# Three blocks of a routed-FFN and attention kernel closed without GpSimd's drain

## The chip, the cores and the metric

The kernel runs on 1 core of one Trainium2 chip. The metric is the device time of one execution in microseconds (us). Five engines work side by side: TensorE (PE, with its weight loads PEld), VectorE (DVE), ScalarE (ACT), GpSimd (POOL) and SyncE (SP), which only issues transfers. Each has its own stream of instructions and meets the others on semaphores.

## The reference

`x` is 16 sequences of 512 tokens of width 256, in 32-bit floats. Three residual steps follow each other:

```python
x = x + 0.5 * ffn(layernorm(x))       # softmax gate over 256 logits, argmax % 8 picks one of
                                      # 8 experts: relu(x @ We[e] + be[e]) * largest probability
x = x + attention(layernorm(x))       # 16 heads of 16, low-rank k and v, a rotary part of 32
                                      # shared by the heads, causal softmax, output projection
x = x + 0.5 * ffn(layernorm(x))       # the same weights as the first
```

## The kernel before

The program is written as four blocks in a row. A small one (line 1425) makes two identity matrices. Then `ffn_phase` (line 52) runs as `f1` from the input to the internal DRAM tensor `x1`, `attention_phase` (line 660) from `x1` to `x2`, and `ffn_phase` again as `f2` from `x2` to the output. Each phase opens one block (line 193 for both FFN phases, line 807 for attention) and gives each of the five engines one function. Inside a block the engines meet only on the semaphores that the code names. At the end of a block all five meet at a barrier, and no engine enters the next block before all have left this one.

**An FFN phase** first goes over 16 groups of 512 tokens: SP loads them (`load_x`, line 197), the gate picks each token's expert, and GpSimd scatters every row into the DRAM tensor `routed` by expert with 64 indirect DMAs (`scatter`, line 251). Then it goes over 71 tiles of 128 rows: SP and ACT load a tile, PE transposes it (line 596) and multiplies it by its expert's weights (line 604), DVE and ACT finish it (lines 507, 514, 339, 523), and GpSimd writes it back to the tokens' places with one indirect DMA per tile (line 278). GpSimd's last instructions wait until all these writes have landed (lines 282 and 283):

```python
                for k in range(SHORT):
                    pool.wait_ge(y_stored[k], 16 * len(range(k, N, SHORT)))
```

**The attention phase** goes over 16 sequences with an order written out by hand. Its start is a short chain for sequence 0: SP loads `x` (line 810), DVE takes the statistics (lines 975, 981), GpSimd the inverse deviation (lines 904, 906), DVE normalises (line 989), PE projects. Beside it GpSimd makes the causal mask (lines 896 to 899), which releases the first PE work (line 1385). In the sequences GpSimd issues 192 transfers of the rotary rows (line 938) and masks the probabilities (line 929); its last instruction there is such a mask. SP stores each sequence (line 856), and its last instruction waits until all stores have landed.

**The end of a block** is made by the library, not by a line of the kernel. In the built program it holds, for the blocks of before: a DRAIN on ACT, PE, DVE and SP that itself adds one to a gathering semaphore; a DRAIN on GpSimd; then GpSimd waits until the gathering semaphore is at 4 and sets the releasing semaphore; the other four wait for that one. The profile books all of this on the line that opens the block (L193, L807, L1425), as sequencer instructions (POOLq, SPq and so on).

Of the kernel before, what the change touches and what calls it, by code (L numbers as in the profile page):

```python
# [51 lines left out]
def ffn_phase(nc, name, psum, const, x_in, x_out, routed, w, weights=None, load_next=None):  # L52
# [15 lines left out]
    with ctx:  # L68
# [121 lines left out]
            row = eng.value_load(at_i[j:j + 1, 0:1], min_val=0, max_val=spare)  # L190
            eng.dma_start(srow[:, j % RING, :], routed[bass.ds(row, P), :]).then_inc(srow_loaded[j % RING], 16)

        with nc.Block() as block:  # L193
            @block.sync
            def _(sp):
                def load_x(n):
# [455 lines left out]
def attention_phase(nc, psum, const, x_in, x_out, w, scratch):  # L652
# [11 lines left out]
    with ctx:  # L664
# [139 lines left out]
            bank, before = pj(b, u)  # L804
            eng.wait_ge(pj_free[bank], before + 1)

        with nc.Block() as block:  # L807
            @block.sync
            def _(sp):
                sp.dma_start(x[:], xv[0]).then_inc(x_loaded, 16)  # L810
# [601 lines left out]
def build(nc, a, rope_table, out):  # L1412
    N = a["x"].shape[0]
    x1 = nc.dram_tensor("x1", [N, D], F32, kind="Internal").ap()
    x2 = nc.dram_tensor("x2", [N, D], F32, kind="Internal").ap()
    routed = nc.dram_tensor("routed", [E * (N + P) + P, ROW], F32, kind="Internal").ap()
    scratch = {k: nc.dram_tensor(f"scratch_{k}", [N // T, D, 2, T], F16, kind="Internal").ap()
               for k in ("q", "k_hi", "k_lo")}
    scratch["nmax"] = nc.dram_tensor("scratch_nmax", [N // T, NG, GH * T], F16, kind="Internal").ap()
    with ExitStack() as ctx:  # L1420
        psum = [ctx.enter_context(nc.psum_tensor(f"bank{i}", [P, 512], F32)) for i in range(8)]
        ident = ctx.enter_context(nc.sbuf_tensor("ident", [P, P], F32))
        identb = ctx.enter_context(nc.sbuf_tensor("identb", [P, P], BF16))
        made = ctx.enter_context(nc.semaphore("ident_made"))
        with nc.Block() as block:  # L1425
            @block.gpsimd
            def _(pool):
                nc.gpsimd.memset(ident[:], 0.0)
                nc.gpsimd.memset(identb[:], 0.0).then_inc(made, 1)
                pool.wait_ge(made, 1)  # L1430
                for m in (ident, identb):
                    nc.gpsimd.affine_select(out=m[:], in_=m[:], compare_op=ALU.not_equal, fill=1.0,
                                            base=0, pattern=[[-1, P]], channel_multiplier=1)
        const = {"ident": ident, "identb": identb}
        ffn, attention = ffn_weights(nc, ctx), attention_weights(nc, ctx)
        ffn_phase(nc, "f1", psum, const, a["x"], x1, routed, ffn, weights=a,
                  load_next=lambda sp: load_attention_weights(sp, attention, a, rope_table))
        attention_phase(nc, psum, const, x1, x2, attention, scratch)
        ffn_phase(nc, "f2", psum, const, x2, out, routed, ffn)
# [30 lines left out]
```

## Time and profile before

| | us |
|---|---|
| median of 3 runs | 1418.41 |
| lowest and highest of them | 1414.36, 1423.06 |
| profiled execution, its own time | 1412.12 |
| its span, first to last instruction | 1410.1 |
| mean granted TensorE clock | 0.945 of 2.4 GHz |

In the profiled execution `f1` ends at 251 us and attention starts at 257 us; attention ends and `f2` starts at 1163 us. PE is busy for 86% of the span, DVE for 75%, ACT for 54%, GpSimd for 50%. The span leaves out about 2 us of the device time that lie before the first and behind the last instruction.

### The profile page before, as it was taken

Reading aid. Unit: us, or ns where it says so; the run is one execution under the profiler, and the core shown is the slowest. Engines: PE = TensorE matmul, PEld = TensorE weight load, DVE = VectorE, ACT = ScalarE, POOL = GpSimd, SP = SyncE. Lnnn points to the kernel's source line nnn. Section 1 sums busy time; section 2 is a strip of 40 time slices with the busy share of each in tenths; the row PEclk is TensorE's granted clock in tenths of the full one; section 3 lists DMA queues with packets and bytes.
Section 4 is the critical chain, followed back from the end, with each engine's and each line's share of the span. In section 5 each row is a group of like instructions: output and inputs, shape, how many; then the busy total and the mean of one; then the engine's idle time right before and its main releaser. Section 6 shows DMA issues by size and latency. Waiting matters only on the chain. (4 is left out here: it accounts for less than half of the span.)

```text
span 1410.1 us, 27864 instructions
## 1 busy us (share of the span) xinstructions
PE 1208.4 (86%) x7802; PEld 746.9 (53%) x7802; DVE 1052.5 (75%) x4314; ACT 764.0 (54%) x1698; POOL 698.0 (50%) x1115
## 2 busy tenths in 40 slices
PE   5674897379999999999999999999999964774994
PEld 4563675225555555555555555555555534663773
DVE  5776797258887887887887887888887716874895
ACT  4674565115555555555565565565565525782663
POOL 2666577233543543543543544544544313664775
PEclk9887899579999999999999999999999997997998
DMA  9423564075556556556556556556645317224562
GB/s 309 135 85 126 165 197 148 31 184 154 139 135 164 150 137 162 154 136 159 156 136 177 139 136 157 159 136 154 163 121 154 81 46 250 85 81 148 171 199 95
DMA packets 150663, 204.92 MB, mean 145 GB/s; under 512 B 19737, under 2 KB 125616, under 8 KB 150384
## 3 DMA queue, kind: packets, MB, share of 16 engines
q1 hardware_dynamic: 119312, 116.31, 27.0%
q0 software_dynamic: 28320, 84.18, 23.8%
q10 hardware_dynamic: 2880, 2.66, 0.7%
q8 instruction: 65, 1.06, 0.3%
q14 instruction: 86, 0.70, 0.2%
HBM read 82.70 MB, written 71.86 MB: 110 GB/s over the span
## 5 line engine op out<-in xcount | busy, mean ns | idle before, releaser
L1209 ACT ACTIVATE at_probs<-bank 128x512 f32<-128x512 f32 (+1 forms) x768 | 389.6, 526 | 349.8 <-PE bank L1326 349.2
L1041 DVE CUSTOM_DVE_ANT_0 at_masked<-bank,at_causal 128x128 bf16<-128x128 f32 (+3 forms) x1024 | 460.8, 482 | 101.0 <-PE bank L1310 97.4
L929 POOL TENSOR_SCALAR_AFFINE_SELECT at_probs<-at_probs 128x256 f32<-128x256 f32 x512 | 202.5, 420 | 435.7 <-ACT at_probs L1209 434.2
L1324 PE MATMUL bank<-at_qs,at_ks_hi 97*128 97x512 f16 (+3 forms) x1024 | 309.4, 302 | 6.0 <-ACT at_probs L1209 2.5
L1326 PE MATMUL bank<-at_qs,at_ks_lo 96*128 96x512 f16 (+3 forms) x1024 | 281.2, 300 | 0.0
L1310 PE MATMUL bank<-at_ks_hi,at_qs 96*128 96x128 f16 (+3 forms) x1024 | 265.2, 301 | 6.3 <-DVE at_nmax L1041 5.2
L604 PE MATMUL bank<-ffn_we,f_sxT 128*128 x568 | 156.9, 400 | 10.3 <-issue 7.1
L1324 PEld LDWEIGHTS bank<-at_qs,at_ks_hi 97*128 97x128 f16 x1024 | 99.0, 97 | 114.9 <-issue 48.8
L1340 PE MATMUL bank<-at_probs,at_v 128*32 128x512 f32 (+3 forms) x2048 | 152.6, 439 | 2.4 <-POOL at_probs L929 1.4
L1326 PEld LDWEIGHTS bank<-at_qs,at_ks_lo 96*128 96x128 f16 x1024 | 100.7, 98 | 93.8 <-issue 47.6
L251 POOL DMA_INDIRECT routed<-f_rows,f_row_i x128 | 123.9, 968 | 51.6 <-issue 32.4
L1310 PEld LDWEIGHTS bank<-at_ks_hi,at_qs 96*128 96x128 f16 x1024 | 99.4, 98 | 81.6 <-DVE at_nmax L1041 16.2
L561 PE MATMUL bank<-ffn_wg,f_xT 128*128 128x256 f32 x512 | 123.1, 396 | 0.0
L604 PEld LDWEIGHTS bank<-ffn_we,f_sxT 128*128 128x128 f32 x568 | 98.1, 193 | 35.0 <-issue 25.2
L1340 PEld LDWEIGHTS bank<-at_probs,at_v 128*32 128x32 f32 x2048 | 63.1, 110 | 94.7 <-issue 83.8
L549 PE MATMUL bank<-ident,f_xn 128*128 128x128 f32 x256 | 43.1, 323 | 78.7 <-ACT f_xn L295 76.5
L561 PEld LDWEIGHTS bank<-ffn_wg,f_xT 128*128 128x128 f32 x512 | 100.7, 202 | 13.6
L339 ACT ACTIVATE f_act_out<-f_pre,f_srow 128x256 f32<-128x256 f32 x142 | 72.2, 508 | 48.1 <-DVE f_pre L514 46.6
L1051 DVE STREAM_TRANSPOSE at_o_T<-bank 128x512 f32<-128x512 f32 x64 | 45.3, 707 | 70.3 <-PE bank L1340 68.5
L278 POOL DMA_INDIRECT x<-f_y,f_to_i x71 | 72.6, 1023 | 39.1 <-DVE f_y L523 22.9
L278 POOL DMA_INDIRECT out<-f_y,f_to_i x71 | 72.5, 1022 | 38.3 <-DVE f_y L523 23.2
L596 PE MATMUL bank<-ident,f_sxn 128*128 128x128 f32 x284 | 56.6, 284 | 37.2 <-DVE f_sxn L507 37.1
(128 smaller groups left out, 1907.4 us busy)
## 6 DMA issues: line engine op xcount, KB each, us to landing
f_srow<-routed SPq DMA_DIRECT2D x130, 130.0 KB, 2.4
at_qs<-at_rot_q POOLq DMA_DIRECT2D x64, 256.0 KB, 3.2
at_ks_hi<-at_rot_k_hi POOLq DMA_DIRECT2D x64, 256.0 KB, 4.5
at_ks_lo<-at_rot_k_lo POOLq DMA_DIRECT2D x64, 256.0 KB, 5.3
f_rows<-in_x SPq DMA_DIRECT2D x16, 512.0 KB, 9.4
at_x<-x SPq DMA_DIRECT2D x16, 512.0 KB, 4.8
scratch_k_hi<-at_k_hi SPq DMA_DIRECT2D x32, 256.0 KB, 3.3
scratch_k_lo<-at_k_lo SPq DMA_DIRECT2D x32, 256.0 KB, 3.3
```

The lines of the kernel that those rows point to most:

```text
L251: nc.gpsimd.indirect_dma_start(out=routed, out_offset=bass.IndirectOffsetOnAxis(ap=row_i[:, n, t:t + 1], axis=0), in_=rows[:, n, t, :], in ...
L278: nc.gpsimd.indirect_dma_start(out=x_out, out_offset=bass.IndirectOffsetOnAxis(ap=to_i[:, j % SHORT:j % SHORT + 1], axis=0), in_=y[:, j % ...
L339: nc.scalar.activation(act_out[:, j % SHORT, :], pre[:, j % SHORT, :], ACT.Relu, scale=srow[:, j % RING, D + 2:D + 3]).then_inc(act_ready, 1)
L561: last = nc.tensor.matmul(out, xT[:, n % 2, c, t * P:(t + 1) * P], wg[:, c, :], start=c == 0, stop=c == DC - 1)
L604: last = nc.tensor.matmul(product_ps[j % SHORT][:, 0:D], sxT[:, j % SHORT, c, :], we[:, c, bass.ds(column, D)], start=c == 0, stop=c == DC ...
L929: nc.gpsimd.affine_select(out=tiles, in_=tiles, compare_op=ALU.is_ge, fill=0.0, base=0, pattern=[[0, 2], [1, P]], channel_multiplier=-1).t ...
L1041: last = nc.vector.tensor_tensor_reduce(masked[:, (p - (p > 2)) % 2, at:at + n], bank[:, at:at + n], causal[:, T - n:T], 1.0, MASKED, ALU. ...
L1209: nc.scalar.activation(probs[:, g % 2, hq, at:at + n], SC[(s + j) % 2][:, 0:n], ACT.Exp, scale=SCALE).then_inc(probs_ready, 1)
L1310: last = nc.tensor.matmul(out[:, at:at + n], qs[0:KC, slot, i * P:(i + 1) * P], ks_hi[0:KC, slot, 0:n], start=True, stop=True)
L1324: nc.tensor.matmul(bank[:, at:at + n], ks_hi[:, slot, keys], qs[:, slot, kt * P:T], start=True, stop=False)
L1326: last = nc.tensor.matmul(bank[:, at:at + n], ks_lo[:, slot, keys], qs[0:KC, slot, kt * P:T], start=False, stop=True)
L1340: last = nc.tensor.matmul(O[32 * hq:32 * hq + 32, kt * P:T], v[:, b % 2, kt, GH * g + hq, :], probs[:, g % 2, hq, K_OFF[kt]:K_OFF[kt] + K_ ...
```

## The change

Both places that open a block in the two phase functions pass one more argument. As `ffn_phase` is called twice, three blocks are affected; the small block of line 1425 keeps its form.

```diff
@@ ffn_phase @@
-        with nc.Block() as block:
+        with nc.Block(no_gpsimd_drain=True) as block:
             @block.sync
@@ attention_phase @@
-        with nc.Block() as block:
+        with nc.Block(no_gpsimd_drain=True) as block:
             @block.sync
```

No instruction of the phases themselves moves: every engine has the same ones in the same order. Only the three block ends differ. There ACT, PE, DVE and SP now have a DRAIN without a semaphore and behind it a semaphore instruction of its own that adds one to the gathering semaphore (one instruction more on each of these four engines). GpSimd has no DRAIN any more: it goes straight to its wait for the gathering semaphore, then sets the releasing one as before.

## Rows read from the trace of the kernel before

**Rows 1.** The page's head and its part 1, busy time by engine.
```profile
span 1410.1 us, 27864 instructions
PE 1208.4 (86%) x7802; PEld 746.9 (53%) x7802; DVE 1052.5 (75%) x4314; ACT 764.0 (54%) x1698; POOL 698.0 (50%) x1115
```
**Rows 2.** Line L193, both FFN block ends: ns min/median/max, first and last start us.
```profile
L193 POOLq EVENT_SEMAPHORE  x4: 17/17/17, 256.8 to 1410.0; - x4
L193 SPq DRAIN  x2: 122/122/123, 232.7 to 1385.5; - x2
L193 PEldq DRAIN  x2: 1027/1027/1027, 240.0 to 1393.2; - x2
L193 ACTq DRAIN  x2: 537/538/538, 242.6 to 1395.7; - x2
L193 DVEq DRAIN  x2: 519/522/524, 245.5 to 1398.7; - x2
L193 POOLq DRAIN  x2: 5862/5866/5869, 250.9 to 1404.0; - x2
```
**Rows 3.** Timeline from f1 into attention: start us, us, engine, instruction, idle before.
```profile
256.98 0.38 SPq L810 DMA_DIRECT2D at_x<-x  x1
256.99 0.10 POOL L896 MEMSET at_power<- 128x4 f32 x1 [7.59 <-POOLq L193]
256.99 1.28 ACT L1165 ACT_TABLE_LOAD   x1 [13.90 <-PEq L193]
261.70 1.40 DVE L975 BATCH_NORM_STATS2 at_stats<-at_x 128x6 f32<-128x256 f32 x4 [1.91 <-DMA at_x<-x]
263.61 0.23 POOL L904 TENSOR_SCALAR at_veps<-at_mv 128x4 f32<-128x4 f32 x1 [5.61 <-DVE at_mv L981]
```
**Rows 4.** Line L807, the attention block's end, columns as in rows 2.
```profile
L807 POOLq DRAIN  x1: 4054/4054/4054, 1145.4 to 1145.4; - x1
L807 SPq COMPARE_BRANCH  x1: 33/33/33, 1162.9 to 1162.9; - x1
L807 SPq DRAIN  x1: 7/7/7, 1163.0 to 1163.0; - x1
```
**Rows 5.** Timeline of GpSimd at attention's end.
```profile
1145.45 0.77 POOL L929 TENSOR_SCALAR_AFFINE_SELECT at_probs<-at_probs 128x256 f32<-128x256 f32 x2 [1.02 <-ACT at_probs L1209]
```
**Rows 6.** Timeline from attention into f2, columns as in rows 3.
```profile
1159.23 0.69 DVE L1078 TENSOR_TENSOR at_res<-bank,at_res 128x512 f32<-128x512 f32 x1 [2.22 <-PE bank L1351]
1159.94 0.38 SPq L856 DMA_DIRECT2D x<-at_res  x1
1163.27 5.57 SPq L197 DMA_DIRECT2D f_rows<-x  x7
```
**Rows 7.** Line L1425, the end of the small block, columns as in rows 2.
```profile
L1425 POOLq DRAIN  x1: 542/542/542, 1.4 to 1.4; - x1
```
**Rows 8.** The chain that ended last, its end: start us, us, what.
```profile
1400.30 0.98 POOL out L278
1401.28 0.30 issue
1401.59 0.98 POOL out L278
```
**Rows 9.** Line L283, GpSimd's waits for its last writes, columns as in rows 2.
```profile
L283 POOLq EVENT_SEMAPHORE  x4: 17/30/43, 250.6 to 1403.7; - x4
```
**Rows 10.** GpSimd's indirect and direct DMAs by line (L251, L278, L938), same columns.
```profile
L251 POOL DMA_INDIRECT routed<-f_rows,f_row_i x128: 954/960/1226, 39.8 to 1290.7; - x128
L278 POOL DMA_INDIRECT x<-f_y,f_to_i x71: 983/985/1224, 152.9 to 248.4; - x71
L278 POOL DMA_INDIRECT out<-f_y,f_to_i x71: 983/985/1217, 1306.6 to 1401.6; - x71
L938 POOL DMA_DIRECT2D at_qs<-at_rot_q x64: 622/630/768, 281.6 to 1103.5; - x64
```
**Rows 11.** Waits of GpSimd, 1270 to 1404 us: us in total, times, longest us.
```profile
POOL out L278 <- DVE f_y L523: 23.2, 23, 15.0
```
**Rows 12.** The chain again, f2's last scatters, first and last of 15.
```profile
1271.82 0.95 POOL routed L251
...
1289.47 0.96 POOL routed L251
```
**Rows 13.** Windows: us, busy (count) of PE, PEld, DVE, ACT, POOL, clock, DMA, GB/s.
```profile
250.00:272.00 22.00, 6.56 (x18) 4.08 (x19) 5.42 (x14) 3.20 (x6) 2.13 (x5) 0.50 0.15 49
280.00:300.00 20.00, 15.41 (x35) 7.33 (x36) 6.35 (x18) 4.07 (x7) 8.01 (x12) 0.77 0.83 204
300.00:320.00 20.00, 15.08 (x51) 5.02 (x51) 17.06 (x74) 4.29 (x8) 5.31 (x6) 0.75 0.61 138
320.00:400.00 80.00, 78.81 (x572) 43.30 (x571) 64.75 (x261) 45.16 (x93) 36.80 (x75) 1.00 0.55 147
```

## The prediction, made before the changed kernel was run

> **What bounds the kernel now.** I read the page's head first [rows 1]. PE is busy 86% of the span, and by its share alone it is the bound. But the change touches no instruction that counts as busy: it touches three places where all five engines meet, and there a share says nothing. So the question at each place is which engine comes last, and what it does before it reports.
>
> The view by source line answers that. At the end of an FFN phase SP, PE, ACT and DVE start their DRAINs at 232.7, 240.0, 242.6 and 245.5 us and are through with them by 246.0 [rows 2]. GpSimd passes its last wait for the stores at 250.6 [rows 9], starts its own DRAIN at 250.9 and needs 5.87 us for it; its two semaphore instructions, which gather and release, come at 256.8 [rows 2]. The timeline shows the five engines start attention together right behind it: SP's load and GpSimd's memset at 256.98 and 256.99, ACT after 13.9 us of idling [rows 3]. So for 5.9 us nothing runs but this DRAIN. At the end of the program the same stands once more: the last store is issued at 1401.59 [rows 8], its landing is seen at 1403.7 [rows 9], the DRAIN starts at 1404.0 and takes 5.86 us, and the two semaphore instructions at 1410.0 are the last thing in the span [rows 2].
>
> At attention's end the DRAIN is there too and costs nothing. It starts at 1145.4 and takes 4.05 us [rows 4], so it is over at 1149.5; SP leaves its wait for the last store at 1162.9 [rows 4], 13.4 us later.
>
> **The change, part by part.** The DRAIN at the end of `f1` goes: 5.87 us, on the path, since the other four engines report 5 us before it even starts. GpSimd goes from its last wait straight to the gathering semaphore, which is already at 4. I take the whole distance from the start of the DRAIN to the semaphore instruction behind it, 5.87 us and 0.04 us of hand-over: **-5.9 us**. What is behind GpSimd on this path moves as one piece. Attention's start is a chain that hangs on SP's load of `x` at 256.98, landed at 261.70, and then on GpSimd's `at_veps` at 263.61 [rows 3]; SP's load is released by the barrier, so it moves with it. The weights of attention were loaded early in `f1` and are not late.
>
> The DRAIN at the end of `f2` goes: 5.86 us and the same hand-over, **-5.9 us** of the span.
>
> The DRAIN at attention's end goes: **0**, covered by SP's wait. The cover is not thin, 13 us against 4: SP's store waits for DVE's last addition at 1159.23 and takes 3 us to land, and `f2` opens with SP's load at 1163.27 [rows 6].
>
> The four other engines get one semaphore instruction more at each of three block ends. The rows price such an instruction on GpSimd at 17 ns [rows 2]. In the FFN ends it lies in the 5 us before GpSimd comes. At attention's end SP is last, after a DRAIN of 7 ns, and its extra instruction is on the path: between 0 (if it merely takes over what the DRAIN did) and 0.12 us (SP's DRAIN in the FFN ends [rows 2]). I take **+0.1 us**.
>
> What GpSimd does in these 5.87 us the trace does not show, and this is the unknown of the sum. In the small block, where it has issued no DMA yet, its DRAIN takes 0.54 us, of which the rest of two selects is most [rows 7]. At attention's end the last mask ends at 1146.22 [rows 5], so 3.3 us of the 4.05 are the DRAIN alone, though its last DMAs were issued 42 us before [rows 10]. So it is neither a wait for engine work nor for data in flight: it is a fixed business that belongs to GpSimd having issued DMAs. Bounds for what returns when it is left out: at best nothing returns, at worst all 5.9 us return at the place where GpSimd is next needed. I take nothing, because within attention GpSimd issues 192 DMAs over 822 us with no DRAIN between, and apart from the first one (768 ns) none of the first kind is far from 630 ns [rows 10]: the business is not something that GpSimd must do to go on.
>
> The sum against the profiled execution: 1412.12 - 5.9 - 5.9 + 0.1 = 1400.4 us. Its own time is 6.3 us under the median of the runs shown; carried to that median it is 1418.4 - 11.7 = **1406.7 us**, 0.8% less. A measurement of this kernel can tell about 1%, 14.2 us, from no change, so what I forecast is a real gain that lies just inside that line.
>
> At one place a page speaks against the change. The trace has DRAINs of 5.87 us on GpSimd and of 7 to 1027 ns elsewhere [rows 2, 4]. The Trainium skill, VectorE: DVE Perf Modes, section "The DRAIN you can't avoid", has boilerplate DRAINs as a constant of about 12 ns on all five engines; by that the change would be worth 0.02 us. The rows decide here, since all engines start only when the long one is over.
>
> **The rivals.**
>
> *The end gives nothing back.* The span ends with the barrier, but the device time is 2.0 us longer (1412.12 against 1410.1), so something behind the last instruction belongs to it. If this waits for GpSimd to be idle anyway, the second 5.9 us only move out of the span, and the time is 1418.4 - 5.8 = 1412.6. For it: GpSimd's DRAIN is long even with nothing in flight, so the engine may really be busy. Against: every write had landed 0.3 us before. The Trainium skill, Runtime: NRT & Kernel Launch, section on the preamble and postamble, has the runtime put a barrier of about 1.5 us behind the kernel that waits for all engines, and a reset of the DMA rings after it; no row here shows them. The same rival in the middle costs little: if GpSimd were busy until 256.8 as before, SP's load would still land at about 255.8 and the statistics be ready at 257.7, and only GpSimd's mask, which no one needs in the first microseconds of the chain, is late.
>
> *More than the sum, by the clock.* Between 250 and 272 us the granted clock is 0.50, the 1.2 GHz level, after PE had idled from 241.0 us on [rows 2], and from 280 to 320 it is 0.75 to 0.77, a mix of both levels, while from 320 on it is 1.00 [rows 13]. PE is busy 15 us of each 20 there, so if a shorter pause lets the 2.4 GHz level hold through, up to half of the stretched share, some 5 us, could come back: 1401.7, past the 1% line. Against: the pause shrinks only from 17 to 11 us, and most of this stretch waits for transfers and for other engines. It can go the other way by as much.
>
> *Slower: the business moves into GpSimd's DMAs.* If leaving it out makes each later DMA do a piece of it, the place is `f2`, where 71 stores follow each other from 1306.6 to 1401.6 at 0.98 us each and an issue of 0.3 [rows 8, 10], and the last 15 scatters are in the chain [rows 12]. The price by the rows is that of the dearest DMA against the median one: 0.24 us for a store, 0.27 for a scatter [rows 10]. The stores have 23.2 - 15.0 = 8.2 us of slack, the waits for DVE without the first one [rows 11]. 71 x 0.24 - 8.2 + 15 x 0.27 = 12.9 us, against 11.7 gained: 1419.6. It decides from 0.23 us per DMA on (19.9 us over 86), and is slower by over 1% from 0.40 on. Against it: no growth over 192 DMAs in attention or over the 135 of an FFN phase.
>
> *The change does not do what it says.* Were the DRAIN replaced by a wait of the same length, the time would stay at 1418. The block ends of the built program speak against it, since nothing stands in its place.
>
> **How the numbers follow.** My forecast has 0.70, the lost end 0.14, the clock 0.09, the slower one 0.03, no effect 0.04. The runs of before lie within 4.7 us of their median, the profiled one 6.3 below it, so the forecast's own range is 1400 to 1412. With the lost end at 1412.6 and the clock's case at 1401.7, 1399 to 1415 leaves out under 2 in 10. Faster by over 1% means under 1404.2: the clock's 0.09 and a sixth of the forecast's 0.70, for a median that falls 2.5 us low, together 0.21. Slower by over 1% needs 0.40 us per DMA, or a wait that nothing shows: 0.02. Within 1%: 0.77.
>
> **What will show it.** In the changed profile GpSimd has no DRAIN on L193 and L807. Its gathering semaphore instruction follows the last wait of line 283 within 0.3 us, and SP's load of `at_x` comes at about 251.1 us instead of 256.98; `f2`'s first load is then at about 1157.5, and the span ends at 1398.4, some 0.5 us behind the last wait. The stores keep 985 ns and the scatters 960. The difference between device time and span stays at 2.0 us; if it grows to 8, the lost end is right. If attention, from its first to `f2`'s first load, is not 906.3 us long as before (1163.27 less 256.98 [rows 3, 6]), the clock or GpSimd's state has a part in it. The forecast is wrong if the first memset of attention starts late while SP's load is early, or if the gap at the end fills up again.

## The result

The changed kernel takes 1405.99 us (median of 7 runs, 1403.22 to 1411.31) against 1416.35 us (median of 7 runs of the kernel before, 1414.36 to 1423.06). The ratio is 0.9921 with a 95% interval of 0.9901 to 0.9941: faster, by 8.4 to 14.0 us. The forecast was 1406.7 us and a gain of 11.7, a ratio of 0.9918 to the 1418.4 us from which it started; the gain measured is 10.4. Of the twelve runs of e2 below, two took 1824.56 and 2093.12 us at granted clocks of 0.64 and 0.56, and its ratio is that of the other ten.

The profiled execution took 1403.22 us, with a span of 1401.4 us. Line L193 of the changed kernel, the two FFN block ends; the columns are those of [rows 2]:

```profile
L193 SPq EVENT_SEMAPHORE  x4: 17/17/17, 233.6 to 1401.4; - x4
L193 PEldq EVENT_SEMAPHORE  x4: 51/51/51, 242.5 to 1401.4; - x4
L193 POOLq EVENT_SEMAPHORE  x4: 17/17/17, 251.6 to 1401.3; - x4
L193 SPq DRAIN  x2: 122/123/124, 233.4 to 1382.6; - x2
L193 DVEq DRAIN  x2: 519/522/524, 246.2 to 1395.9; - x2
L193 POOLq COMPARE_BRANCH  x2: 38/38/38, 251.4 to 1401.1; - x2
```

The DRAIN of 5.87 us is no longer among them. GpSimd leaves the branch behind its last wait at 251.4 and is at the gathering semaphore at 251.6. SP, PE, ACT and DVE report on semaphore instructions of their own, four in all on each (two per block), and long before GpSimd. To be laid beside [rows 9] and [rows 3] are the waits for the last stores, line L283, and the timeline into attention. The waits:

```profile
L283 POOLq EVENT_SEMAPHORE  x4: 17/30/43, 251.3 to 1401.0; - x4
```

The timeline:

```profile
251.80 0.10 POOL L896 MEMSET at_power<- 128x4 f32 x1 [1.68 <-POOLq L193]
251.81 0.38 SPq L810 DMA_DIRECT2D at_x<-x  x1
251.81 1.28 ACT L1165 ACT_TABLE_LOAD   x1 [7.99 <-PEq L193]
256.61 1.41 DVE L975 BATCH_NORM_STATS2 at_stats<-at_x 128x6 f32<-128x256 f32 x4 [2.01 <-DMA at_x<-x]
258.52 0.23 POOL L904 TENSOR_SCALAR at_veps<-at_mv 128x4 f32<-128x4 f32 x1 [5.71 <-DVE at_mv L981]
```

ACT's idling before its table load fell from 13.90 to 7.99 us and GpSimd's from 7.59 to 1.68, both by 5.91. The chain behind it is the old one, only earlier: 4.80 us from SP's load to DVE's first statistics (4.72 before), 1.91 more to `at_veps` (1.91 before). The memset stands 0.01 us before the load, so GpSimd is not busy with something when attention opens.

The attention block's end, line L807, beside [rows 4]:

```profile
L807 SPq EVENT_SEMAPHORE  x2: 17/17/17, 1159.6 to 1159.7; - x2
L807 POOLq EVENT_SEMAPHORE  x2: 17/17/17, 1159.6 to 1159.7; - x2
L807 SPq COMPARE_BRANCH  x1: 41/41/41, 1159.3 to 1159.3; - x1
L807 SPq DRAIN  x1: 7/7/7, 1159.5 to 1159.5; - x1
```

SP is the last to report, as before, now with an instruction more between its DRAIN and GpSimd's gathering.

To see what else moved, the span can be cut at four instructions: the last store of `f1` (line 278), SP's first load of attention (line 810), SP's first load of `f2` (line 197), the last store of `f2`. Each row is one profiled execution, in us:

| kernel | f1 up to its last store | to attention's load | attention | f2 up to its last store | to the span's end |
|---|---|---|---|---|---|
| before | 248.42 | 8.56 | 906.29 | 238.32 | 8.50 |
| changed | 249.14 | 2.67 | 908.00 | 239.01 | 2.60 |
| e1, f1's alone removed | 249.82 | 2.69 | 909.23 | 239.69 | 8.50 |
| e2, attention's alone | 248.08 | 8.56 | 909.48 | 241.14 | 8.49 |
| e3, f2's alone | 249.50 | 8.54 | 905.82 | 243.63 | 2.61 |
| changed, again (e6) | 249.50 | 2.67 | 909.92 | 241.37 | 2.60 |

The two narrow columns hold the whole effect, 5.89 us and 5.90 us, and repeat to 0.02 us. The wide columns move by 1 to 5 us from one execution to the next, and not with the DRAIN alone: attention takes 909.48 us in e2, which keeps the DRAIN ahead of it, and 908.00 in the changed kernel. That is why the two profiled spans differ by 8.7 us only, and the medians by 10.4.

### The profile page after: what moved, and what is told of

It is laid out like the page before. It is cut to its first block and busy times, and to the rows that moved or that the text cites. A ratio compares the mean times of both kernels' runs of the same rounds, so it can differ in the third digit from the quotient of the medians.

```text
span 1401.4 us, 27873 instructions
## 1 busy us (share of the span) xinstructions
PE 1211.7 (86%) x7802; PEld 749.9 (54%) x7802; DVE 1050.9 (75%) x4314; ACT 763.3 (54%) x1698; POOL 698.3 (50%) x1115
## 3 DMA queue, kind: packets, MB, share of 16 engines
q8 instruction: 65, 1.06, 0.3%
## 5 line engine op out<-in xcount | busy, mean ns | idle before, releaser
L251 POOL DMA_INDIRECT routed<-f_rows,f_row_i x128 | 124.0, 969 | 52.3 <-issue 32.4
L278 POOL DMA_INDIRECT x<-f_y,f_to_i x71 | 72.6, 1023 | 39.7 <-DVE f_y L523 23.0
L278 POOL DMA_INDIRECT out<-f_y,f_to_i x71 | 72.7, 1024 | 38.4 <-DVE f_y L523 22.9
```

The lines of the kernel that those rows point to most:

```text
L251: nc.gpsimd.indirect_dma_start(out=routed, out_offset=bass.IndirectOffsetOnAxis(ap=row_i[:, n, t:t + 1], axis=0), in_=rows[:, n, t, :], in ...
L278: nc.gpsimd.indirect_dma_start(out=x_out, out_offset=bass.IndirectOffsetOnAxis(ap=to_i[:, j % SHORT:j % SHORT + 1], axis=0), in_=y[:, j % ...
```

## The experiments

**Which DRAIN is worth what (e1, e2, e3).** Each removes one of the three, against the kernel before.

```diff
 # e1: only f1's block          (e3: == "f2")
-        with nc.Block() as block:
+        with nc.Block(no_gpsimd_drain=name == "f1") as block:
 # e2: only the attention block
-        with nc.Block() as block:
+        with nc.Block(no_gpsimd_drain=True) as block:
```

Expected of e1:

> Only the block of f1 is closed without GpSimd's DRAIN; attention and f2 keep theirs. My theory (each FFN block's DRAIN of 5.87 us is on the path and vanishes whole): 5.9 us less, ratio 0.9958 to the kernel before; in the profile SP's load of at_x follows the last wait of line 283 by 0.5 us instead of 6.4, and the DRAIN at the end of f2 is 5.87 us again. Rival (GpSimd is busy with it anyway, and its next instruction waits): ratio 1.000 to 0.998, with GpSimd's first memset of attention late by some 5.9 us while SP's load is early.

Measured: ratio 0.9955 (0.9936 to 0.9975), medians 1411.49 us against 1416.89. In its profile attention opens 2.69 us behind the last store instead of 8.56, and `f2`'s DRAIN is where it was:

```profile
L193 POOLq DRAIN  x1: 5865/5865/5865, 1403.8 to 1403.8; - x1
```

Expected of e2:

> Only the attention block is closed without GpSimd's DRAIN. My theory: 0 us, ratio 1.000, because that DRAIN of 4.05 us ends 13 us before SP's last wait; the DRAINs of both FFN blocks stay at 5.87 us. Rival (what a DRAIN does is put off to the next one): the one at the end of f2 grows by 3.3 us or more and the ratio is 1.002 or above.

Measured: ratio 1.0001 (0.9981 to 1.0021). The hidden DRAIN is worth nothing, and the FFN ones do not grow when it is gone; of e2:

```profile
L193 POOLq DRAIN  x2: 5862/5866/5869, 250.5 to 1409.7; - x2
```

Expected of e3:

> Only the block of f2, the last of the program, is closed without GpSimd's DRAIN. My theory: 5.9 us less, ratio 0.9958, and the device time of the profiled execution stays 2.0 us above its span. Rival (what follows the last instruction waits for GpSimd anyway): the span shrinks by 5.9 us but the device time does not, ratio 1.000, and the difference of the two is about 8 us.

Measured: ratio 0.9969 (0.9950 to 0.9988), which holds the 0.9958 expected and excludes 1.000. The profiled execution took 1411.98 us with a span of 1410.1, a difference of 1.9 us. So the end of the program gives its 5.9 us back in device time too, and the rival of a lost end is out.

**Do they add up (e6).** The changed kernel once more.

> The changed kernel again, unchanged, beside runs of the kernel before on one chip. My theory (the two DRAINs on the path add up, the hidden one counts nothing): ratio 0.9917, and the product of the two single removals, 0.9955 and 0.9969, is 0.9924. Rival (attention or f2 gives part of it back when both are gone, as attention's 908.0 us against 906.3 in the first pair of profiles may suggest): ratio 0.994 or above.

Measured: ratio 0.9919 (0.9887 to 0.9951), medians 1408.47 us against 1420.61. The product of e1 and e3 is 0.9924. The rival at 0.994 lies inside the interval, and at the very edge of that of the first comparison (0.9901 to 0.9941). The table above shows both gaps closed fully in the same execution, so nothing comes back there. Within attention it is less clear: 908.0, 909.2 and 909.9 us in the three executions without `f1`'s DRAIN, 905.8, 906.3 and 909.5 in the three with it. That a microsecond or two comes back inside attention is neither shown nor excluded by these.

**What the DRAIN does (e4).** The changed kernel with DRAINs at chosen places in GpSimd's code, these among them:

```diff
+                nc.gpsimd.drain()     # L267: before the first scatter
...
+                    if n == 1:
+                        nc.gpsimd.drain()     # L276: 4 scatters, in flight
+                        nc.gpsimd.drain()     # L277
                 scatter(NG_ - 1)
+                nc.gpsimd.drain()     # L279: 60 scatters since the last, some in flight
+                nc.gpsimd.drain()     # L280
...
                     pool.wait_ge(y_stored[k], 16 * len(range(k, N, SHORT)))
+                nc.gpsimd.drain()     # L290: 71 stores, all landed
+                nc.gpsimd.drain()     # L291
...
+                nc.gpsimd.drain()     # L969: attention, no DMA since the last DRAIN
                 load_rope(0, 0)
+                nc.gpsimd.drain()     # L971: 3 transfers, in flight
+                nc.gpsimd.drain()     # L972
```

> The changed kernel with DRAINs on GpSimd put at known places, singly and in pairs: in each FFN phase one before its first DMA, two behind the first 4 scatters (still in flight), two behind all 64, two behind the last landed store; in attention one before its first transfer, two behind its first three, two at its end, 40 us after its last. Theory A (a toll that every DRAIN pays once GpSimd has issued a DMA in this phase): the second of a pair is as long as the first, 3 to 6 us. Theory B (a DRAIN waits for work that GpSimd has left behind from its DMAs, or does it): the first of a pair is long, 3.3 us in attention and 5.9 us in the FFN phases, the second under 0.2 us. Theory C (a wait for data in flight): the first behind the scatters is longer than the 2.4 us of their landing, and the first behind landed stores is short; the kernel before speaks against C already. In all, a DRAIN before any DMA is under 0.6 us.

Measured, by line, columns as in [rows 2]. (This run and e5 and e7 are single executions, read for the length of instructions and not for their time.)

```profile
L267 POOLq DRAIN  x2: 1368/1402/1436, 2.7 to 1163.4; - x2
L276 POOLq DRAIN  x2: 8169/8370/8570, 37.3 to 1194.9; - x2
L279 POOLq DRAIN  x2: 14806/14806/14806, 126.9 to 1284.2; - x2
L280 POOLq DRAIN  x2: 41/41/41, 141.7 to 1299.0; - x2
L290 POOLq DRAIN  x2: 5846/5846/5846, 247.8 to 1405.2; - x2
L291 POOLq DRAIN  x2: 34/34/34, 253.6 to 1411.1; - x2
L969 POOLq DRAIN  x1: 34/34/34, 279.0 to 279.0; - x1
L971 POOLq DRAIN  x1: 6707/6707/6707, 280.6 to 280.6; - x1
L972 POOLq DRAIN  x1: 47/47/47, 287.3 to 287.3; - x1
```

Theory B stands: the first of a pair is long, the second takes 0.03 to 0.05 us, and one with no DMA since the last and no work running takes 0.03 us as well. A toll on every DRAIN (A) is out. The one at L279 is long because it also has to wait for scatters that GpSimd still had to issue: their last issue ends 9.84 us after the DRAIN starts. My bound of 0.6 us for a DRAIN before any DMA was too low: the one at L267 takes 1.37 to 1.44 us, because it starts while GpSimd still runs its memsets and iotas, and ends 0.07 us behind the last of them.

Theory C is not out altogether. Behind landed stores the DRAIN is long, which C denied. But where data is still in flight, the DRAIN waits for that too. At L971 only three transfers are outstanding. The last is issued at 281.08 us and lands 6.0 us later, at about 287.1; the DRAIN ends at 287.28, 5.6 us behind the end of that issue. The DRAIN at L276, behind 4 scatters, ends 1.7 to 2.1 us behind its last issue. Had only the count mattered, both would have ended within 0.4 us, by the price per DMA that the next two runs give.

**How the time depends on the DMAs (e5, e7).** Both put DRAINs behind counted DMAs that had landed; in the FFN phases behind waits for them, in attention at the end of a sequence. Two more in e5 (L275, L287) have no such wait in front: they only set the count back.

```diff
 # e5 (f1: 64 scatters, then 1 store; f2: 16 scatters, then 8 stores)
+                    if n == 12 and name == "f2":
+                        nc.gpsimd.drain()                  # L275 of e5, 48 scatters
...
+                pool.wait_ge(scattered, 16 * GT * NG_)
+                nc.gpsimd.drain()                          # L278 of e5
...
+                    if j == N - 1 - (1 if name == "f1" else 8):
+                        nc.gpsimd.drain()                  # L287 of e5, 70 and 63 stores
...
+                nc.gpsimd.drain()                          # L290 of e5, behind the last landed store
...
+                    if b in (0, 1, 3, 7, 15):
+                        nc.gpsimd.drain()                  # L977 of e5
 # e7 (f1: 64 scatters + 3 stores, then 68; f2: 64 scatters + 40 stores, then 31)
+                    if j == (2 if name == "f1" else 39):   # behind waits for those stores
+                        nc.gpsimd.drain()                  # L285 of e7
...
+                nc.gpsimd.drain()                          # L288 of e7, behind the last landed store
...
+                    if b in (2, 5, 10, 15):
+                        nc.gpsimd.drain()                  # L975 of e7
```

> The changed kernel with DRAINs on GpSimd behind a known number of its DMAs since the last one, all of them landed: in f1 64 scatters, then 1 store; in f2 16 scatters, then 8 stores; in attention, each at the end of a sequence some 10 us after the last transfer, 21, 12, 24, 48 and 87. The earlier run showed that the second of two DRAINs takes 0.04 us, so the first does or awaits something that the DMAs left. Theory A (so much per DMA): the times rise with the count, the single store costs under 0.2 us, the 8 some 0.7. Theory B (a flag: once there was a DMA, the DRAIN does one fixed round): 1 store costs the same 5.9 us as 71, and the attention DRAINs are 3 to 4 us whatever the count. Theory C (something that goes on by itself and ends some microseconds behind the last DMA): the attention DRAINs, 10 us later, are short; the 4.05 us of the kernel before, 40 us later, speak against it.

> The changed kernel with DRAINs on GpSimd at further counts. The earlier probe gave, for landed indirect DMAs since the last DRAIN, 0.126, 0.697, 1.351, 5.287 and 5.846 us at 1, 8, 16, 64 and 71, which is 0.04 us and 0.082 us for each; but the kernel before has 135 and takes 5.869. Theory A (all DMAs count, up to about 71 that are kept): in f1 behind 64 scatters and 3 stores, all landed, 5.5 us, then at its end behind 68 stores 5.6 us; in f2 behind 64 scatters and 40 stores 5.87 us, then behind 31 stores 2.6 us. Theory B (only the stores count, the scatters having been settled on the way): in f1 0.3 us, in f2 3.3 us; the ends as in A. In attention, direct transfers behind 45, 36, 60 and 51 of them: 3.7, 3.0, 4.9 and 4.2 us beyond the last mask by 0.082 us each if nothing is capped; 87 and 192 gave 3.0 and 3.3, so the 60 may fall under it.

Measured in e5, the line asked in single stretches of the span (ns, start us):

```profile
L290 POOLq DRAIN  x1: 126/126/126, 257.1 to 257.1; - x1
L290 POOLq DRAIN  x1: 697/697/697, 1422.2 to 1422.2; - x1
L278 POOLq DRAIN  x1: 1351/1351/1351, 1306.9 to 1306.9; - x1
L278 POOLq DRAIN  x1: 5287/5287/5287, 138.5 to 138.5; - x1
L977 POOLq DRAIN  x5: 1849/2827/4789, 372.0 to 1154.9; - x5
```

and in e7, the lines over the whole span:

```profile
L285 POOLq DRAIN  x2: 5540/7048/8555, 157.0 to 1376.7; - x2
L288 POOLq DRAIN  x2: 2569/4082/5596, 255.8 to 1428.9; - x2
L975 POOLq DRAIN  x4: 3809/4786/5769, 480.7 to 1158.4; - x4
```

L290 and L278 are 1, 8, 16 and 64 DMAs, the two of L285 67 and 104. A line through them is 0.04 us and 0.082 us for each DMA: 0.12, 0.70, 1.35, 5.29, 5.53, 8.57 against 0.126, 0.697, 1.351, 5.287, 5.540, 8.555 measured. The two of L288, behind 31 and 68 stores, take 2.569 and 5.596 us (line: 2.58 and 5.62). The same slope fits attention's direct transfers once the two masks still running when the DRAIN starts (0.79 us) are taken off: 36, 45, 51 and 60 transfers give 3.02, 3.75, 4.24 and 4.97 us, by the line 2.99, 3.73, 4.22 and 4.96. Of e5's five there, 21, 12, 24 and 48 transfers give 1.79, 1.06, 2.03 and 4.00 (line: 1.76, 1.02, 2.01, 3.98), but 87 give 3.01, which is 36 by the line. So for landed DMAs the DRAIN's time is a count of GpSimd's own, scatters and stores alike; theories B (a flag) and C of e5 and theory B of e7 (only the stores count) are out. With the last ones still in flight the line holds as well, as long as the count is large: behind their last issue the DRAINs of L279 of e4 and L275, L287 of e5 take 4.96, 3.99, 5.20 and 5.78 us for 60, 48, 63 and 70 DMAs (line: 4.96, 3.98, 5.21, 5.78). The landing then lies within the time of the count; it shows where the count is 3 or 4. My cap at about 71 is out too: 104 were counted in full.

Yet the kernel before has 135 since its start and pays 5.87 us, and attention has 192 and pays 3.3. By the line these are 71 and 39 DMAs, that is 64 = 135 - 71 and 153 = 3 x 51 fewer than were issued. The 87 of e5 are 51 short as well. The missing ones were settled on the way, and in attention the trace shows where. GpSimd's waits before its transfers of line 938 in the changed kernel, in us, times, longest:

```profile
POOL at_qs L938 <- issue: 3.2, 3, 1.1
POOL at_ks_hi L938 <- issue: 1.3, 1, 1.3
```

The three pauses of 1.07 us stand before the transfers with the numbers 61, 112 and 163 of attention, 51 apart, in the kernel before as here. The pause of 1.33 us at the 23rd is new. It is in the changed kernel, in its repetition and in e1, which all leave `f1`'s DRAIN out, and in none of the others. A DRAIN between moves the pauses: in e4 they stand before the transfers 64, 115 and 166, the first of them the 61st since the DRAIN of L971, and in e5 one stands before the 166th, the 61st since the DRAIN behind the 105th.

The 64 scatters are settled at one place too: before the 50th store of each FFN phase, when 64 and 49 DMAs are outstanding. In the kernel before:

```profile
219.58 1.15 POOL L278 DMA_INDIRECT x<-f_y,f_to_i  x1 [1.20 <-issue]
1372.77 0.98 POOL L278 DMA_INDIRECT out<-f_y,f_to_i  x1 [0.78 <-issue]
```

Between most stores GpSimd idles 0.30 us; before the 50th it idles 0.64 to 1.92 us in all twelve FFN phases of the six executions of the table, and 0.30 us in all six of e4, e5 and e7, which have a DRAIN on the way. What is left is 49 and the last 22, the 71 of the line.

The reading that fits all of this is that GpSimd keeps what its DMAs leave until there is no more room, and then settles a batch, at about 0.02 us each (1.07 over 51, 1.33 over the 71 of `f1`) instead of 0.082. The places and the counts are measured; the room that runs out is inferred, and what sets its size is open.

## Why the prediction was right, point by point

**The time, 1406.7 us against 1405.99: closer than the gain.** The kernel before came out at 1416.35 us in this comparison, 2.1 us under the 1418.4 from which the forecast started, and the gain was 10.4 us, 1.3 under the 11.7. That the two nearly cancel is chance; the gain is what the mechanism is held to, and 11.7 lies within its 8.4 to 14.0.

**The DRAIN at f1's end, -5.9 us: right.** The gap closed from 8.56 to 2.67 us, 5.89; e1 alone gave a ratio of 0.9955, 6.4 us of 1417.

**The DRAIN at f2's end, -5.9 us: right.** The gap went from 8.50 to 2.60 us. Device time less span stayed at 1.8 us (2.0 before), so nothing behind the last instruction waited for GpSimd. e3 gave 4.4 us by its ratio, with 5.9 in its interval.

**The DRAIN at attention's end, 0: right.** e2 gave 1.0001; SP's wait for the last store covers it.

**The extra semaphore instruction, +0.1 us: right.** At attention's end SP goes from its DRAIN to `f2`'s first load in 0.31 us (1159.49 to 1159.80) instead of 0.23 (1163.04 to 1163.27), 0.08 more.

**What the DRAIN is: half right.** I called it a fixed business that belongs to GpSimd having issued DMAs. It belongs to them, but it is not fixed: it is 0.082 us for each that has not been settled. That the two FFN phases agree to 7 ns comes from their having 71 left each. Nor is the count all of it: where a transfer has not landed, the DRAIN waits for that as well (L971 of e4); at the block ends all had landed. I also took it that GpSimd need not do it to go on. It does it on its way, but rarely, in cheap batches, and without the DRAIN one more batch of 1.33 us falls into attention, where GpSimd has waits to spare. So the slower rival had its mechanism in part right: the business does move into the DMAs. Its price was wrong. It asked for 0.23 us on each of 86 DMAs; what came is one pause in 192, and the DMAs themselves kept their time, the stores a median of 985 ns and the scatters 960, as in [rows 10]:

```profile
L251 POOL DMA_INDIRECT routed<-f_rows,f_row_i x128: 955/960/1226, 39.4 to 1287.7; - x128
L278 POOL DMA_INDIRECT out<-f_y,f_to_i x71: 983/985/1237, 1305.2 to 1398.8; - x71
```

**The clock: no gain from it.** The same windows as in [rows 13]:

```profile
250.00:272.00 22.00, 11.65 (x27) 6.19 (x28) 7.07 (x17) 3.79 (x7) 2.25 (x6) 0.57 0.16 50
280.00:300.00 20.00, 12.87 (x32) 6.43 (x31) 7.11 (x18) 5.92 (x10) 7.43 (x11) 0.82 1.00 233
300.00:320.00 20.00, 18.01 (x54) 6.01 (x53) 16.88 (x79) 3.16 (x6) 3.67 (x6) 0.59 0.42 96
```

The shorter pause did not keep the clock up: it fell to the 1.2 GHz level at 245.0 us in both profiles. Counted from SP's load of `at_x`, it was low for 44.4 of attention's first 70 us, against 35.8 before; so the rival's 5 us did not come, and this profile has more of the low level, not less. In the other profiles it is 45.5 us in e1 and e6, 45.6 in e2 and 38.7 in e3. The four with 44.4 us or more have attention at 908.0 to 909.9 us, the two with less at 905.8 and 906.3. That goes with the scatter of attention; that the shorter pause causes it is not shown, since e2 keeps the long one.

**The 12 ns of the page: not about these DRAINs.** The Trainium skill, VectorE: DVE Perf Modes, section "The DRAIN you can't avoid", gives its constant of about 12 ns for the DRAINs of the runtime's preamble and postamble. The ones here close a block of the kernel, so the sentence did not speak against the change, and no run contradicts it.

**The places in time: off by the other phases' scatter.** I wrote 1157.5 us for `f2`'s first load and 1398.4 for the span; they are 1159.8 and 1401.4. `f1` took 0.7 us more, attention 1.7 and `f2` 0.7, all within what the table shows from run to run.

## What to carry to other kernels

A barrier's cost is read from the engine that reports last. GpSimd's DRAIN there was bookkeeping for its own DMAs and not a wait for data, because semaphores had already told of every landing; where they do, it can go. Where they do not, the DRAIN also waits for the data (6.7 us behind three transfers in e4), and leaving it out takes that wait away. Ask first whether another engine reports later still; of three equal edits here two gave 5.9 us each and one nothing. Where a DRAIN has to stay behind many GpSimd DMAs, its time follows from their number.

## What the runs showed of the hardware that I had not expected

- A DRAIN on GpSimd takes 0.03 to 0.05 us with nothing to settle and no work running, and 0.082 us more for each DMA that GpSimd has issued and not settled, indirect and direct alike, even 36 us after the last one has landed.
- It also waits for data in flight: behind three direct transfers in e4 it ended 5.6 us behind the last issue, 0.2 us behind the last landing.
- Left alone, GpSimd settles its direct transfers of attention 51 at a time in pauses of 1.07 us, four times cheaper for each than in a DRAIN, if it is 51 that each pause settles, as the counts say.
- In six profiled executions `f2` took 238.3 to 243.6 us up to its last store. The time for which the clock was at its lower level within it was 50.6 us in the shortest and 62.7 in the longest, but 63.9 in one of 241.4, so the clock explains part of that scatter at most.
